# Cross-attention and an FP4 feed-forward on eight cores: whole-row products for the maxima, batch 0 without stacks, plain fp32 products in the feed-forward

**Profile.** The page is one execution under the profiler, slowest core; times in us unless marked ns, Lnnn a source line. Parts: engine busy times, 40 slices in busy tenths (PEclk is TensorE's granted clock), DMA queues, the critical chain, the costliest instruction groups (busy, mean ns, idle before and its releaser), DMA issues.

```text
span 142.0 us, 2766 instructions; the slowest of 8 cores (134.7 to 142.0 us)
## 1 busy us (share of the span) xinstructions
PE 102.6 (72%) x1021; PEld 77.7 (55%) x1021; DVE 95.5 (67%) x208; ACT 73.0 (51%) x145; POOL 70.8 (50%) x85
## 2 busy tenths in 40 slices
PE   0002367500797279999999799999998997798992
PEld 0001122100354248778777377677997887797781
DVE  2516689950697016573649998818899989999921
ACT  3046349294085034554434889795683456644310
POOL 3032972993049980009408301200977868999500
PEclk9999999999999999999999999999999999999999
DMA  2999687889268992348103000000000000000110
GB/s 67 260 317 332 206 245 175 185 188 197 78 153 126 192 239 85 136 125 162 24 0 123 0 5 0 1 5 0 5 2 5 0 0 5 0 5 7 30 49 29
DMA packets 11999, 13.35 MB, mean 94 GB/s; under 512 B 4104, under 2 KB 10448, under 8 KB 11984
## 3 DMA queue, kind: packets, MB, share of 16 engines
q1 hardware_dynamic: 11984, 13.14, 37.2%
HBM read 10.40 MB, written 2.71 MB: 92 GB/s over the span
## 4 chain that ended last, share of the span: by engine, by line
PE 33%; DMA 24%; DVE 16%; issue 8%; SPq 6%; POOL 5%; ACT 5%; ACTq 0%; POOLq 0%
DMA key_stack<-key_rows 10%; DMA key_t<-in_keys_t 7%; PE psum L1136 6%; PE psum L1230 5%; PE psum L1128 5%; PE psum L1199 5%; DMA query_rows<-q_lo 4%; DMA key_rows<-k_lo 4%; PE psum L1076 3%; DVE w_raw L808 3%; PE psum L1105 3%; DVE w_g L814 3%; SPq L249 2%; PE psum L1084 2%; DVE neg_max L759 2%
## 5 line engine op out<-in xcount | busy, mean ns | idle before, releaser
L759 DVE TENSOR_REDUCE neg_max<-psum 100x1 f32<-100x361 f32 x64 | 30.5, 521 | 19.6 <-PE psum L1199 18.0
L546 ACT ACTIVATE probs<-psum 128x400 f32<-128x400 f32 (+1 forms) x48 | 22.7, 505 | 17.5 <-PE psum L1230 17.1
L1199 PE MATMUL psum<-key_stack,query_stack 96*100 96x361 f16 x48 | 19.6, 457 | 10.5 <-DMA key_stack<-key_rows 9.7
L1230 PE MATMUL psum<-query_stack,key_stack 97*128 97x200 f16 (+1 forms) x96 | 18.1, 301 | 0.9 <-ACT probs L546 0.4
L418 POOL TENSOR_TENSOR w_part_hi<-w_g,w_top 128x1536 fp32r<-128x1536 f32 (+1 forms) x3 | 8.2, 2738 | 18.6 <-DVE w_g L802 18.6
L1199 PEld LDWEIGHTS psum<-key_stack,query_stack 96*100 96x100 f16 x48 | 7.5, 166 | 15.0 <-DMA key_stack<-key_rows 10.4
L1128 PE MATMUL psum<-probs,val_ones 128*17 128x100 f32 (+1 forms) x384 | 12.5, 280 | 3.5 <-issue 3.5
L1230 PEld LDWEIGHTS psum<-query_stack,key_stack 97*128 97x128 f16 (+1 forms) x96 | 10.7, 130 | 6.2 <-issue 2.1
L1128 PEld LDWEIGHTS psum<-probs,val_ones 128*17 128x17 f32 (+1 forms) x384 | 9.3, 108 | 5.4 <-issue 4.4
L1204 PE MATMUL psum<-k_hi,q_hi 32*100 32x361 f16 x16 | 7.1, 527 | 6.3 <-issue 4.5
L1136 PE MATMUL psum<-wgu_hi,x_hi 128*100 128x352 f32 x32 | 10.9, 340 | 0.0
(11 more groups left out here) (106 smaller groups left out, 263.2 us busy)
## 6 DMA issues: line engine op xcount, KB each, us to landing
key_stack<-key_rows SPq DMA_DIRECT2D x12, 180.5 KB, 5.1
val_ones<-in_values SPq DMA_DIRECT2D x4, 408.0 KB, 5.7
key_t<-in_keys_t SPq DMA_DIRECT2D x4, 361.0 KB, 9.5
query_stack<-query_rows SPq DMA_DIRECT2D x12, 100.0 KB, 4.0
w_raw<-in_w_gate SPq DMA_DIRECT2D x1, 768.0 KB, 9.6
w_raw<-in_w_up SPq DMA_DIRECT2D x1, 768.0 KB, 11.3
key_rows<-k_hi SPq DMA_DIRECT2D x4, 180.5 KB, 5.2
key_rows<-k_lo SPq DMA_DIRECT2D x4, 180.5 KB, 5.8
```

The source lines that it names most:

```text
L546: nc.scalar.activation(probs[kt][0:rows, j, :, :].rearrange("p g q -> p (g q)"), psum[0:rows, SCORE + n % 2, 0:GS * S], ACT.Exp).then_inc( ...
L759: nc.vector.tensor_reduce(neg_max[b % 2][:, h:h + 1], psum[0:S, MAXB + (H * b + h) % MAX_BANKS, 0:L], AX.X, ALU.max, negate=True).then_inc ...
L1199: last = nc.tensor.matmul(dst, query_stack[0:SPLIT_ROWS, b % STACKS, a, c, :], key_stack[0:SPLIT_ROWS, b % STACKS, a, :], start=True, stop ...
L1230: last = nc.tensor.matmul(dst, key_stack[0:used, b % STACKS, a, n0:n0 + rows], query_stack[0:used, b % STACKS, a, :, :].rearrange("p c q - ...
```

**Old kernel.**

| what | before |
|---|---|
| time, median of 3 runs | 146.09 us |
| profiled execution, span of the slowest core | 142.0 us |
| busy: PE, DVE, ACT, POOL | 102.6, 95.5, 73.0, 70.8 us |
| granted TensorE clock on that core | full in every slice |
| bytes that DMA moved | 13.35 MB |
| VectorE's last reading of a maximum starts | 89.4 us |
| busy from 100 to 120 us: PE, DVE | 19.09, 18.24 us |

**Task.**

```python
def _L0_xattn_ref(q, encoder_k, encoder_v, encoder_attention_mask, wo_w, wo_b):
    qh = _split_heads(q)
    kh = _split_heads(encoder_k)
    vh = _split_heads(encoder_v)
    scores = jnp.einsum('bhqd,bhkd->bhqk', qh, kh) + encoder_attention_mask
    weights = jax.nn.softmax(scores, axis=-1)
    ctx = jnp.einsum('bhqk,bhkd->bhqd', weights, vh)
    ctx = ctx.transpose(0, 2, 1, 3).reshape(q.shape[0], q.shape[1], -1)
    return jax.nn.relu(ctx @ wo_w.T + wo_b)
...
def fp4_quant_dequant(x):
    xb = x.reshape(shape[:-1] + (shape[-1] // BLOCK, BLOCK))   # BLOCK = 16
    scale = jnp.max(jnp.abs(xb), axis=-1, keepdims=True) / 6.0
    scale = jnp.maximum(scale, jnp.float32(1e-12))
    xn = xb / scale
    idx = jnp.searchsorted(_MID, jnp.abs(xn))
    q = _GRID[idx] * jnp.sign(xn) * scale
    return q.reshape(shape)
...
gate = fp4_linear(x, w_gate)        # both sides through fp4_quant_dequant
y = fp4_linear(x, w_up)
h = jax.nn.silu(gate) * y
return fp4_linear(h, w_down)
...
x = x + _L0_xattn_ref(_layernorm(x, axis=-1), ctx_1024, ctx_1024, mask_Bx1xSxS2_ff0, L0_xattn_wo_w, L0_xattn_wo_b)
x = x + _L0_ffn_ref(_layernorm(x, axis=-1), L0_ffn_w_gate, L0_ffn_w_up, L0_ffn_w_down)
```

**Patch.** The new kernel takes the maxima from products of 128 rows, in which the rows of all other heads are zero, with the high parts alone; VectorE adds the mask as it reads them. Batch 0 has no stack: its scores are sums of products of 32 rows, with the maxima added by a product of their own. For batches 1 to 3 the key stack still goes through DRAM, while the queries' stack is built in place and turned on TensorE. The keys of batch 0 are loaded right behind its x, and the mask, x and values have an order of their own. Weights, x and h are kept as one fp32 tile each and the products take them as fp32, one matmul a call, between other work (`gate_up(u, n)`, `down(u, k)`); `split_product`, `w_parts`, `w_split`, `low_x`, `low_h`, `sum_rows` and `turn_reciprocals` go, and the attention is turned and divided by its sums with queries on partitions. `w_magic` is one pass, the first four units take silu through tanh, and TensorE does products of a zero tile where its list says `warm` and `fill`. The lists of all engines are ordered anew. The core of the diff:

```diff
+def max_head(n):
+    j, k, c = n // GS, n // 2 % HALVES, n % 2
+    return 2 * JS * k + 2 * j + c
...
-            def spill_queries(b, part):
-                sp.wait_ge(s[("q_high", "q_low")[part]], 2 * b + 2)
-                spill(flat_heads((q_hi, q_lo)[part][b % 2][:, :, :, :]), query_rows[b][part], q_spilled[b][part])
-            def stack_queries(b, part):
-                slot_free(b)
-                sp.wait_ge(q_spilled[b][part], 16)
-                for r in ((0, 1), (2,))[part]:
-                    stack(query_rows[b][part], flat_heads(query_stack[:, b % STACKS]), r, q_stacked[b])
+                for r, of in STACK_PARTS:
+                    if of == part:
+                        dst = key_stack[PAIR * r:PAIR * (r + 1), b - DIRECT, :, :].rearrange("p (k j) n -> p k j n", k=HALVES)
+                        src = key_rows[b][part].rearrange("(j p) k n -> p k j n", j=JS)
+                        sp.dma_start(dst, src).then_inc(k_moved[b], 16)
...
             load_x()
+            load_keys(0)
             load_mask()
+            load_x_rest()
+            load_mask_rest()
+            load_keys(1)
+            load_values(0)
+            stack_ones()
+            load_keys(2)
+            load_values(1)
             load_weight(0)
-            stack_ones()
-            load_keys(0)
-            load_keys(1)
             load_weight(1)
-            load_keys(2)
-            spill_queries(0, 1)
-            spill_keys(0, 0)
+            load_keys(3)
+            load_projection()
+            load_bias()
+            load_values(2)
             load_weight(2)
-            spill_queries(1, 0)
+            load_values(3)
             spill_keys(1, 0)
-            spill_keys(0, 1)
-            stack_keys(0, 0)
-            spill_queries(0, 0)
-            spill_queries(1, 1)
             spill_keys(1, 1)
-            stack_queries(1, 0)
+            spill_keys(2, 0)
+            spill_keys(3, 0)
             stack_keys(1, 0)
-            stack_queries(1, 1)
-            load_keys(3)
+            spill_keys(2, 1)
             stack_keys(1, 1)
-            stack_queries(0, 0)
-            stack_queries(0, 1)
-            spill_queries(2, 0)
-            stack_keys(0, 1)
-            spill_keys(2, 0)
-            stack_max(0)
-            spill_queries(2, 1)
-            stack_queries(2, 0)
-            spill_keys(2, 1)
-            load_values(0)
...
+            def low_queries(b):
+                pool.wait_ge(s["q_normed"], b + 1)
+                pool.wait_ge(s["q_high"], 2 * (b - DIRECT + 1))
+                for c in range(2):
+                    nc.gpsimd.tensor_tensor(in_stack(b % 2, LOW, c), q_norm[:, b, :].rearrange("s (a c n) -> s a c n", c=2, n=DH)[:, :, c, :],
+                                            in_stack(b % 2, 0, c), ALU.subtract).then_inc(s["q_low"], 1)
...
+            def w_dequantize(i):
+                pool.wait_ge(s["w_gridded"], i + 1)
+                pool.wait_ge(s["w_scaled"], i + 1)
+                nc.gpsimd.tensor_tensor(by_block(w_raw[i][:, :]), by_block(w_g[i][:, :]), per_block(w_scale[i][:, :], P, w_n[i]),
+                                        ALU.mult).then_inc(s["w_dequantized"], 1)
...
+            def high_queries(b):
+                act.wait_ge(x_loaded[b], 16)
+                act.wait_ge(s["q_shift"], b + 1)
+                if b < DIRECT + 2:
+                    act.wait_ge(s["q_cleared"], 2)
+                else:
+                    act.wait_ge(s["stack_turned"], 2 * (b - DIRECT - 1))
+                src = x_in[:, b, :].rearrange("s (a c n) -> s a c n", c=2, n=DH)
+                for c in range(2):
+                    dst = queries[b % 2][:, c::2, 0:LOW].rearrange("s a (t n) -> s a t n", t=2)[:, :, :, DH * c:DH * (c + 1)]
+                    nc.scalar.activation(dst, src[:, :, c, :].unsqueeze(2).broadcast_to([S, PAIRS, 2, DH]), ACT.Identity,
+                                         bias=q_shift[:, b:b + 1], scale=q_rstd[:, b:b + 1]).then_inc(s["q_high"], 1)
...
+            def copy_high(b, j):
...
+                rows = slice(PAIR * j, PAIR * (j + 1))
+                nc.scalar.copy(q_high_t[b % 2][rows, j, :, :].rearrange("p g q -> p (g q)"), high_turn[rows, :]).then_inc(s["high_copied"], 1)
...
+            def copy_stack(b, half):
+                act.wait_ge(s["stack_turned"], 2 * (b - DIRECT) + half + 1)
+                if b >= 2:
+                    act.wait_ge(s["scores_ready"], UNITS * (b - 1))
+                dst = q_stack[b % 2][:, PAIRS * half:PAIRS * (half + 1), :]
+                nc.scalar.copy(dst.rearrange("p h q -> p (h q)"), stack_turn).then_inc(s["stack_copied"], 1)
...
             def w_magic(i):
                 act.wait_ge(s["w_ratioed"], i + 1)
                 if i == 0:
                     act.wait_ge(s["mask_summed"], 1)
-                nc.scalar.activation(w_g[i][:, :], w_raw[i][:, :], ACT.Abs, scale=ROUND).then_inc(s["w_abs"], 1)
-                act.wait_ge(s["w_abs"], i + 1)
-                act.wait_ge(s["cleared"], 6)
-                nc.scalar.activation(w_g[i][:, :], w_g[i][:, :], ACT.Relu, bias=minus_least[:, :]).then_inc(s["w_above"], 1)
-                act.wait_ge(s["w_above"], i + 1)
-                nc.scalar.activation(w_g[i][:, :], w_g[i][:, :], ACT.Identity, bias=least[:, :]).then_inc(s["w_magic"], 1)
+                nc.scalar.activation(w_g[i][:, :], w_raw[i][:, :], ACT.Abs, scale=ROUND).then_inc(s["w_magic"], 1)
...
             def take_silu(u):
                 act.wait_ge(s["gate_ready"], u + 1)
                 if u >= slots["h"]:
                     act.wait_ge(s["h_gridded"], u - slots["h"] + 1)
+                if u < EARLY:
+                    nc.scalar.activation(silu[u % slots["h"]][:, :], gate[u % len(SETS)], ACT.Tanh, scale=0.5).then_inc(s["silu_ready"], 1)
+                    return
...
+            def clear_high(i):
+                nc.vector.memset(q_high_t[i][:, :, :, :], 0.0).then_inc(s["high_cleared"], 1)
...
+            def read_max(b, place):
+                h = max_head(place)
+                if place == 0:
+                    dve.wait_ge(mask_loaded[b], 16)
+                    if b < DIRECT:
+                        dve.wait_ge(s["max_cleared"], b + 1)
+                dve.wait_ge(s["max_ready"], H * b + place + 1)
+                col = max_col(b, h)
+                i = (H * b + place) % MAX_BANKS
+                nc.vector.tensor_tensor_reduce(sifted[i][:, :], psum[0:S, MAXB + i, 0:L], mask_t[:, b, :], 1.0, LOWEST,
+                                               ALU.add, ALU.max, maxima_of[b][:, col:col + 1]).then_inc(s["max_read"], 1)
...
-            def read_max(b, h):
-                if h == 0 and b >= 2:
-                    dve.wait_ge(s["nm_turned"], b - 1)
-                dve.wait_ge(s["max_ready"], H * b + h + 1)
-                nc.vector.tensor_reduce(neg_max[b % 2][:, h:h + 1], psum[0:S, MAXB + (H * b + h) % MAX_BANKS, 0:L], AX.X, ALU.max,
-                                        negate=True).then_inc(s["max_read"], 1)
...
             def w_round(i):
                 dve.wait_ge(s["w_magic"], i + 1)
-                nc.vector.tensor_tensor(w_raw[i][:, :], w_raw[i][:, :], w_g[i][:, :], ALU.add).then_inc(s["w_rounded_last"], 1)
+                nc.vector.scalar_tensor_tensor(w_raw[i][:, :], w_g[i][:, :], LEAST, w_raw[i][:, :], ALU.max, ALU.add).then_inc(s["w_rounded"], 1)
...
-            def low_x(b):
-                dve.wait_ge(s["x_high"], b + 1)
-                nc.vector.tensor_tensor(x_t[b % slots["x"]][1][:, :, :].rearrange("p k t -> p (k t)"), x_turn,
-                                        x_t[b % slots["x"]][0][:, :, :].rearrange("p k t -> p (k t)").bitcast(F32), ALU.subtract).then_inc(s["x_low"], 1)
...
-            def low_h(u):
-                hi, lo = (part[:, :, :].rearrange("p k t -> p (k t)") for part in h_t[u % slots["h"]])
-                dve.wait_ge(s["h_high"], u + 1)
-                if u >= slots["h"]:
-                    dve.wait_ge(s["part_summed"], u - slots["h"] + 1)
-                nc.vector.tensor_tensor(lo, h_turn[u % 2], hi.bitcast(F32), ALU.subtract).then_inc(s["h_low"], 1)
...
+            def warm(n):
+                pe.wait_ge(s["blanked"], 1)
+                for i in range(n):
+                    nc.tensor.matmul(psum[:, MISC if i else ATT, :], blank[:, 0:P], blank[:, :], start=True, stop=True)
+            def fill(n, after=None, bank=MISC):
+                if after:
+                    what, count = after
+                    pe.wait_ge(*{"stack": (s["stack_copied"], count), "max": (s["clamped"], count)}[what])
+                for _ in range(n):
+                    nc.tensor.matmul(psum[:, bank, :], blank[:, 0:P], blank[:, :], start=True, stop=True)
...
+            def turn_high(b, after=None):
+                if b == 0:
+                    pe.wait_ge(s["ident16_ready"], 1)
+                pe.wait_ge(s["q_paired"], 2 * (b + 1))
                 if after:
                     wait_turn_bank(after)
```

(199 more changed lines are left out.)

1519 lines of the change are left out of this document (760 added, 759 removed).

**Predicted.** The prediction took the supply of score maxima first, then the feed-forward's chain, to bound the kernel. It summed 146 - 6 - 12 - 8 + 6 + 3 = 129 us, range 119 to 140 us.

**Outcome.** Change in run time: -15.5%.

| | before | after |
|---|---|---|
| time, median of 5 runs each | 146.61 us | 123.78 us |
| span of the profiled execution's slowest core | 142.0 us | 120.8 us |
| ratio, 95% interval | | 0.8448 [0.8365, 0.853] |

Two of the five runs of the new kernel had a die at a lower clock (132.7 and 136.1 us); the ratio leaves them out.

The account below looks back on a forecast made before the run.

Parts of the forecast that it names:

- The start: Start of the kernel: batch 0's keys loaded ahead of the weights and scored without stacks, 6 us less.
- The stalls of the maxima on the stacks: VectorE's 18.0 us idle on products behind stacks going through DRAM: maxima from whole rows need no stack, 12 us less.
- The feed-forward: Plain fp32 products on TensorE: 8 us less for down, 9 us for gate and up; 8 us counted, much lying beside VectorE.
- The accumulating maxima: 64 maxima add the mask while reducing; a second instruction to read the accumulator costs up to 12 us, counted at 6.
- Zero products, counted at 3 us of cost with other things: Zero products, more score products for batch 0 and scheduling many small pieces: together 3 us more.
- The strongest way to a time that isn't faster: Accumulating maxima cost all 12 us, VectorE limits from start to end, fp32 products give nothing back: 148 us.

**Why the prediction was right, and where a step of it failed.**

The main cause: the end follows the last maximum at a nearly fixed distance (53.6 us after, 52.6 us before, and 52.7 to 53.6 us on the slowest core of every run that left the feed-forward as it was), and the last maximum is read 22.2 us sooner, at 67.2 instead of 89.4 us. Two things do this, and both are needed. The maxima no longer wait for stacks that go through DRAM: with the wait for the key stack alone put back, the new kernel took 141.8 us instead of 123.8 us, 0.979 of the kernel before instead of 0.845. And zero products keep TensorE at its full speed from the first maximum on: without them the new kernel took 133.8 us, 0.930 of the kernel before. With both undone it took 147.7 us, 1.039 of it, so without these two nothing of the gain of 15.5% is left. One by one the undoings made the span 19.0 and 11.2 us longer, together 24.7 us and not 30.2 us, so they overlap: the stall itself brings TensorE's clock down (0.50 while it lasted and for some 12 us behind it).

- *The start, forecast at 6 us less.* The first maximum came 9.1 us earlier (8.1 instead of 17.2 us). But that alone moves nothing: with the wait put back and the zero products out, the first maximum still came at 8.8 us and the last at 91.9 us, later than before. The head start is lost at the next stall, so what it is worth by itself isn't shown.
- *The stalls of the maxima on the stacks, forecast at 12 us less.* The mechanism was right. The wait put back cost 18 us of time, of which 15.0 us are the wait itself; but it is a longer stall than the ones that the change took away. In the kernel before TensorE stood for the key stack for 9.7 us in two waits (in total, times, longest):

```profile
PE psum L1199 <- DMA key_stack<-key_rows: 9.7, 2, 8.7
```

So whether 12 us was too much or too little stays open. The forecast had taken the waits of VectorE, 18.0 us, and supposed that a third would come back as queueing. VectorE took the work in the time that it had stood idle: from 20 to 40 us it is busy for 18.7 us, where it had been for 13.7.
- *The feed-forward, forecast at 8 us less.* This step failed, in its sign. It divided the busy times of the groups by their counts, three parts of up to 10.9 us over 32, and added the parts. But the three fp32r products of a trio overlap in the pipeline, and each part's busy time counts the others' share again. The chain of work that ended last shows them end to end. Before (start, length in us, count):

```profile
99.70 1.93 PE psum L1136 x12
...
134.04 2.34 PE psum L1136 x18
```

and after:

```profile
102.11 0.59 PE psum L1242 x2
...
107.66 1.73 PE psum L1266 x8
```

Twelve fp32r products of 352 columns took 1.93 us, 0.16 us each, so a trio is 0.48 us, while one fp32 product (two instructions) takes 0.59 us. For 256 columns 18 took 2.34 us, a trio 0.39 us, against 1.73 us for four, 0.43 us. Over 32 and 24 products that is (0.59 - 0.48) x 32 + (0.43 - 0.39) x 24 = 4.5 us more, not 17 us less. The runs agree: three fp32r products put back into the new kernel made its span 3.1 us shorter (119.5 us of time), and one fp32 product put into the old one made its feed-forward stretch 3.6 us longer (148.5 us of time).
- *The accumulating maxima, forecast at up to 12 us and counted at 6 us.* Each did bring a second instruction: 64 readings of the accumulator took 5.2 us, 81 ns each, beside 525 ns for the main one. The size was right, with ScalarE's 186 ns too high for VectorE. What they cost in time wasn't tried. The Trainium skill, page "VectorE: DVE Perf Modes", section "Two Vector instructions with no wait between them", says that an operation which also writes out its accumulator is two instructions; the trace agrees, with 64 and 64.
- *Zero products, counted at 3 us of cost with other things.* This failed in its sign too: without the zero products the new kernel took 10 us more (133.8 us). The old profile showed the room for it, and the forecast passed over it: the product of 361 columns took 508 ns up to 60 us and 319 ns at 80 us, in a kernel whose granted clock reads full. The cost of the other things under this head, more score products and small pieces, wasn't measured.
- *The strongest way to a time that isn't faster*, VectorE full from start to end, didn't come: it is busy for 90.4 us of 120.8, less than the 95.5 us of before.

So the range held, and the time came out 5 us below the forecast, but the sum is right in part by luck: the feed-forward was taken about 12 us too low (8 us less instead of 3 to 4 more), the zero products some 13 us too high (3 us of cost instead of 10 us of gain), and these two errors cancel. Which of the other terms made the 5 us isn't shown.

On the clock: with the wait put back, the granted clock fell to 0.50, the level of 1.2 GHz, while TensorE stood still for the stack, and the maxima's products took 508 ns behind it until the clock read 1.00, 2.4 GHz, again, and 318 ns from there. The two do not always go together. In the old kernel and in the new one without zero products, products of the first 60 us took the same 508 ns though their column reads 1.00; and with both undone it reads 1.00 even while TensorE stood still for the stack, and 0.50 only from 84 us on, with TensorE at work again after 2 us in which it was busy for 1.2 us (length, busy time of PE, PEld, DVE, ACT and POOL with counts, granted clock, DMA share, GB/s):

```profile
24.00:28.00 4.00, 0.00 (x0) 0.00 (x0) 0.00 (x0) 0.00 (x0) 0.00 (x0) 1.00 0.44 173
...
84.00:88.00 4.00, 3.85 (x18) 3.07 (x19) 2.58 (x12) 2.22 (x6) 2.59 (x1) 0.50 0.01 4
```

So the level of TensorE up to 60 us is read here from the durations, 508 against 318 ns, and not from the column. Why the column reads full there stays open. The Trainium skill, page "TensorE: Matmul & The Clock Gate", section "Single matmul latency", gives (398 + N) / 2.4 ns for a single warm bf16 product on the full array; an estimate by it is 316 ns for 361 columns, and the trace has 318 for fp16 ones.

**What to carry to other kernels.**

Before costing TensorE's groups, compare one product's duration early and late in the trace: if it differs as here, 508 against 319 ns, the engine is slow in a part of the span, whatever the clock column says, and work that looks useless may pay for itself by bridging gaps. Taking a wait away only helps if the list of the engine behind it has no next wait in the same place, so ask what stands in order behind the wait. Sum pipelined products from the chain or from starts, never from the busy times of groups that overlap.

**What the runs showed that I had not expected.**

- Zero products of 22.6 us on the busiest engine made the new kernel 10 us faster (133.8 to 123.8 us). In the old kernel 37.1 us of them brought no gain (147.4 us beside 145.9 us); there the granted clock read 0.50 to 0.67 from 12 to 40 us and the maxima's products were fast only behind that, so it doesn't show what full speed from the start would bring to the old order of work.
- Three fp32r products end to end, 0.48 us for 352 columns, took less than one fp32 product, 0.59 us. With three in place of one the new kernel took 119.5 us; that run left out the forming of the low parts, and what they would cost in it wasn't tried.
- The granted clock reads 1.00 at the start of a run where products take 508 ns, as long as they do at 0.50 in other stretches, and with both undone it read 1.00 through 12 us in which TensorE did nothing.
